# Diffusion over a graph as one matrix polynomial, with the first norm, two attention rows and some broadcasts moved

## What was changed

The polynomial in the 256x256 matrices is now formed first, with one division by row_sum left out: with B = `linked` and R = diag(1/row_sum), `inner = w2*R*B + w3*R*B*R*B` and `reach = w0*R^-1 + w1*B + B*inner`, which takes two products of 256x256, and `reach` is multiplied once with the hidden rows. The other terms of the sum, x and the mix, are scaled by row_sum instead (the mix through degree^2 in its variance), and the norm behind it takes `EPS*row_sum^2`; ScalarE and GpSimd take over the scaling of the mix and its addition. The diff, cut to its core:

```diff
 # GpSimd
             roots(0)
-            then(nc.gpsimd.memset(ones[:, :], 1.0))
-            then(nc.gpsimd.affine_select(out=before[:, :], ...))
-            then(nc.gpsimd.memset(pick[:, :, :].bitcast(f32), 0.0))
-            fill(pick[:, :, :], 0, [[-1, 2 * H], [0, P]], 1)
-            then(nc.gpsimd.memset(spread[:, :, :, :].bitcast(f32), 0.0))
-            fill(spread[:, :, :, :], 0, [[-2, 8], [-1, 2], [0, FF]], 1)
             then(nc.gpsimd.memset(headmask[:, :, :], 0.0))
...
             pool.wait_ge(small_in, SMALLS)
+            then(nc.gpsimd.memset(ones[:, :], 1.0))
+            then(nc.gpsimd.affine_select(out=before[:, :], ...))
...
-            roots(1)
+            for t in range(T):
+                pool.wait_ge(var_ready, T + t + 1)
+                nc.gpsimd.tensor_tensor(rstd[:, t:t + 1], veps[:, t:t + 1], minus_half[:, t:t + 1], ALU.pow)\
+                    .then_inc(rstd_ready, 1)
+                pool.wait_ge(mix_scaled, t + 1)
+                nc.gpsimd.tensor_tensor(mixed[:, t, :], mixed[:, t, :], x_rows[:, t, :], ALU.add).then_inc(mix_ready, 1)
             roots(2)
+            pool.wait_ge(masks_ready, 1)
+            then(nc.gpsimd.memset(spread[:, :, :, :].bitcast(f32), 0.0))
+            fill(spread[:, :, :, :], 0, [[-2, 8], [-1, 2], [0, FF]], 1)
+            then(nc.gpsimd.memset(pick[:, :, :].bitcast(f32), 0.0))
+            nc.gpsimd.affine_select(out=pick[:, :, :], ...).then_inc(selectors_ready, 1)
 # ScalarE
-            steps_part(0, 8)
             xT_part(0, 0)
+            act.wait_ge(turn_ready, 1)
-            steps_part(8, 20)
+            steps_part(0, 20)
...
-            for t in range(T):
-                act.wait_ge(hr_ready, t + 1)
-                copy(cur_hi[:, 0, t, :], hr[:, t, :]).then_inc(cur_rounded, 1)
             yT_part(0, (4, 5))
+            walk_high()
             copy(count[:, :, :], ...).then_inc(count_ready, 1)
-            diffuse(0, (2, 7))
-            diffuse(1, (3, 4))
+            inner_high()
+            for t in range(T):
+                act.wait_ge(centred_ready, t + 1)
+                act.wait_ge(rstd_ready, T + t + 1)
+                nc.scalar.activation(mixed[:, t, :], mixed[:, t, :], ACT.Copy, scale=rstd[:, t:t + 1]).then_inc(mix_scaled, 1)
             xT_part(1, 4)
+            act.wait_ge(waT_full, 1)
+            copy(waT, bank[0][0:2 * H, :]).then_inc(waT_ready, 1)
 # VectorE
+            for t in range(T):
+                norm_rows(0, xn[:, t, :], xa[:, t, :], t)
             dve.wait_ge(edges_in, 32)
             go(V.tensor_copy(edges[:, :, :], edges_i[:, :, :]))
...
+            xT_part(0, 1)
...
-            for t in range(T):
-                norm_rows(0, xn[:, t, :], xa[:, t, :], t)
-            xT_part(0, 1)
...
+            for t in range(T):
+                go(V.tensor_scalar(reach[:, t, :], linked[:, t, :].bitcast(f32), diffusion[:, 1:2], None, ALU.mult))
+            for t in range(T):
+                go(V.tensor_scalar(inner[:, t, :], linked[:, t, :].bitcast(f32), degree_w[:, 0, t:t + 1], None, ALU.mult))
+            for t in range(T):
+                sl = reach[:, t, t * P:(t + 1) * P]
+                go(V.scalar_tensor_tensor(sl, ident[:, :], row_sum_w[:, t:t + 1], sl, ALU.mult, ALU.add))
+            for t in range(T):
+                dve.wait_ge(walk_rounded, t + 1)
+                V.scalar_tensor_tensor(walk_lo[:, t, :], linked[:, t, :].bitcast(f32), degree[:, t:t + 1],
+                                       walk_hi[:, t, :].bitcast(f32), ALU.mult, ALU.subtract).then_inc(walk_ready, 1)
+            for t in range(T):
+                go(V.tensor_scalar(x_rows[:, t, :], xa[:, t, :], row_sum[:, t:t + 1], None, ALU.mult))
+            for t in range(T):
+                dve.wait_ge(twice_full, T)
+                V.scalar_tensor_tensor(inner[:, t, :], bank[2][:, t * N:(t + 1) * N], degree_w[:, 1, t:t + 1],
+                                       inner[:, t, :], ALU.mult, ALU.add).then_inc(inner_made, 1)
+            for t in range(T):
+                V.tensor_tensor(inner_lo[:, t, :], inner[:, t, :], inner_hi[:, t, :].bitcast(f32), ALU.subtract)\
+                    .then_inc(inner_ready, 1)
             mixture(0)
-            diffuse(0)
+            for t in range(T):
+                dve.wait_ge(inner_full, T)
+                V.tensor_tensor(reach[:, t, :], bank[7][:, t * N:(t + 1) * N], reach[:, t, :], ALU.add)\
+                    .then_inc(reach_ready, 1)
             mixture(1)
-            diffuse(1)
+            summed_rows(0)
+            variance(2, 0, xb[:, 0, :], eps_row_sum[:, 0:1])
+            summed_rows(1)
+            variance(2, 1, xb[:, 1, :], eps_row_sum[:, 1:2])
             norm_rows(2, xn[:, 0, :], xb[:, 0, :], 0)
             norm_rows(2, xn[:, 1, :], xb[:, 1, :], 1)
 # TensorE
-            attn_out("out0", 0).then_inc(o_full, 1)
+            attn_out("out0", 0, range(0, 2))
             pe.wait_ge(linked_ready, 2)
-            pe.wait_ge(cur_ready, 2)
-            diffuse(0, (2, 7))
-            attn_out("out0", 1).then_inc(o_full, 1)
+            pe.wait_ge(walk_ready, 2)
+            linked_times(2, walk_hi, walk_lo, twice_full)
+            attn_out("out0", 0, range(2, C)).then_inc(o_full, 1)
+            attn_out("out0", 1, range(0, 2))
+            pe.wait_ge(inner_ready, 2)
+            linked_times(7, inner_hi, inner_lo, inner_full)
+            attn_out("out0", 1, range(2, C)).then_inc(o_full, 1)
+            pe.wait_ge(reach_ready, 2)
+            for t in range(T):
+                product(bank[2 + t][:, :], lambda s: reach[:, s, t * P:(t + 1) * P], lambda s: hr[:, s, :], T)\
+                    .then_inc(reached_full, 1)
-            diffuse(1, (3, 4))
-            attention_weights(1, 6, 1)
-            idle_turns(5, 9)
-            diffuse(2, (2, 7))
-            attention_weights(0, 6, 0)
-            idle_turns(5, 7)
-            attention_weights(0, 6, 1)
-            idle_turns(5, 7)
-            attention_weights(0, 6, 2)
-            idle_turns(5, 3)
+            for m in range(C):
+                ins = mm(bank[0][0:2 * H, :], attblk[:, m, :], w1t.at(m), start=m == 0, stop=m == C - 1)
+            ins.then_inc(waT_full, 1)
             xT_made(1, xn, (4, 5), (0,))
-            attention_weights(0, 6, 3).then_inc(wa_full, 1)
-            idle_turns(5, 12)
             xT_made(1, xn, (4, 5), (1,))
-            logits(6, 0, 1, (0,))
-            idle_turns(2, 5)
-            logits(6, 0, 1, (1,))
+            logits(7, 0, 1, (0,))
+            pe.wait_ge(waT_ready, 1)
+            for kc in range(C):
+                ins = nc.tensor.transpose(bank[6][:, kc * A2:kc * A2 + 2 * H], waT[:, kc * P:(kc + 1) * P], ...)
+            ins.then_inc(wa_full, 1)
+            logits(7, 0, 1, (1,))
...
+            pe.wait_ge(selectors_ready, 1)
             gate_spread(0, (4, 5, 7, 6))
...
             xT_made(2, xn, (4, 1), (1,))
-            attention_weights(1, 7, 3).then_inc(wa_full, 1)
+            attention_weights(7, 1)
+            attention_weights(7, 3).then_inc(wa_full, 1)
...
-            for j in range(4):
+            for j in range(2):
                 broadcast(PAIR[j], 2 * j, alT_hi, alT_lo, src_full)
+            rows_split("q1", bank[5][:, :], 0, (2, 3)).then_inc(q_full, 1)
+            broadcast(PAIR[2], 4, alT_hi, alT_lo, src_full)
+            rows_split("gat1", bank[3][:, :], 1, (0,))
+            broadcast(PAIR[3], 6, alT_hi, alT_lo, src_full)
+            rows_split("gat1", bank[3][:, :], 1, (1,))
             node_terms(0, 4)
-            rows_split("q1", bank[5][:, :], 0, (2, 3)).then_inc(q_full, 1)
-            rows_split("gat1", bank[3][:, :], 1).then_inc(hx_full, 1)
+            rows_split("gat1", bank[3][:, :], 1, (2, 3)).then_inc(hx_full, 1)
```

More of the change, by code:

```diff
@@ L129, in gps_two_layers @@
         qT = ekT
+        waT = ekT[0:2 * H, 0:2, :].rearrange("p c n -> p (c n)")
         with nc.sbuf_tensor("xT_hi", [P, C, N], f32r) as xT_hi:
@@ L140, in gps_two_layers, with square @@
         high = [b[:, i, t * D:(t + 1) * D] for b in (both_hi, both_lo) for i in range(2) for t in range(T)]
[L141 to L144, removed]
+        def square(b, i):
+            return b[:, i, 0:T * N].rearrange("p (t n) -> p t n", t=T)
+        walk_hi, walk_lo = square(both_hi, 0), square(both_lo, 0)
+        inner_hi, inner_lo = square(both_hi, 1), square(both_lo, 1)
+        reach = xn[:, 0, :].rearrange("p (t n) -> p t n", t=T)
+        x_rows = sb("x_rows", [P, T, D])
+        b_down1 = x_rows[0:EXPERTS[1], 0, :]
         mixed = v
@@ L149, in gps_two_layers @@
         far = sb("far", [P, T, N])
+        inner = far
         iota_i = far[:, 0, :].bitcast(i32)
@@ L154, in gps_two_layers @@
         g_a = hr
-        g_b = diffused
+        g_b = x_rows
         x1g = xn
@@ L178, in gps_two_layers @@
         qsum = sb("qsum", [P, T, H])
-        degree = sb("degree", [P, T])
-        degree_w = sb("degree_w", [P, STEPS, T])
+        degrees = sb("degrees", [P, 8, T])
```

(120 more changed lines are left out.)

56 lines of the change are left out of this document (26 added, 30 removed).

## What the kernel has to compute

```python
xn = layernorm(x)
# layer 0, graph part: STEPS = 3, w = diffusion_weights
h = xn @ W + b
adj = symmetric 0/1 adjacency of the 8192 edges, plus eye(N)
row_sum = adj.sum(axis=1, keepdims=True)
adj = adj / maximum(row_sum, 1.0)
out, cur = w[0] * h, h
for i in range(3):
    cur = adj @ cur
    out = out + w[i + 1] * cur
gnn = relu(out)
# layer 0, mix: attention without a score matrix, then a norm
o = attention(xn) @ w_out.T
mix = (o - mean(o)) * rsqrt(var(o) + EPS) * gamma
x = x + gnn + mix
x = x + top2_experts(layernorm(x))        # w_gating, w1, w2
# layer 1, graph part: two attention convolutions, of which the first is
h1 = (layernorm(x) @ W1).reshape(n, 8, 64)
alpha_s, alpha_d = einsum(h1, a_src1), einsum(h1, a_dst1)
logits = leaky_relu(alpha_s[src] + alpha_d[dst], 0.2)
# softmax over the edges of each target, weighted sum of h1; then mix and experts again
```

## Baseline

| | us |
|---|---|
| median of 3 runs (range) | 212.05 (211.38 to 212.07) |
| time of the profiled execution | 212.06 |
| its span in the profile | 210.3 |
| TensorE busy | 202.8 (96%) |
| TensorE weight loads busy | 143.5 |
| VectorE busy | 147.2 (70%) |
| ScalarE busy | 69.7 |
| GpSimd busy | 28.5 |
| mean granted TensorE clock | 0.991 |

### One profiled run, no edit

How to read it: one execution, slowest core, us unless ns; L and a number is a source line. 1 busy time by engine, 2 the same in 40 slices (tenths; PEclk the granted TensorE clock), 3 DMA queues, 4 the chain that set the end, 5 groups by cost and what they waited for, 6 DMA issues and landing times.

```text
span 210.3 us, 2933 instructions
## 1 busy us (share of the span) xinstructions
PE 202.8 (96%) x1012; PEld 143.5 (68%) x1012; DVE 147.2 (70%) x425; ACT 69.7 (33%) x162; POOL 28.5 (14%) x42
## 2 busy tenths in 40 slices
PE   6899999999999999999999999999989999999993
PEld 4786465577567999874456878889874464688741
DVE  3899999977899562249553867996973788936302
ACT  2703866234220102126022049970355212104200
POOL 3870010000110100000117038000200011110000
PEclk9999999999999999999999799999999999999999
DMA  6998999975032140009100000000009100000002
GB/s 201 350 383 268 265 406 414 409 284 188 13 86 115 34 168 0 3 14 313 72 0 0 3 2 0 0 3 0 0 27 323 52 0 0 0 5 0 0 0 100
DMA packets 8957, 23.65 MB, mean 112 GB/s; under 512 B 2408, under 2 KB 2408, under 8 KB 8944
## 3 DMA queue, kind: packets, MB, share of 16 engines
q1 hardware_dynamic: 8656, 23.42, 31.2%
q10 hardware_dynamic: 288, 0.07, 0.1%
HBM read 22.95 MB, written 0.52 MB: 112 GB/s over the span
## 4 chain that ended last, share of the span: by engine, by line
PE 86%; DVE 10%; DMA 1%; issue 1%; POOL 0%; DVEq 0%
PE bank L1225 13%; PE bank L1251 12%; PE bank L1343 10%; PE bank L1355 10%; PE bank L1300 7%; PE bank L1262 4%; PE bank L1399 3%; PE bank L1306 3%; PE bank L1367 3%; DVE ring L838 3%; PE bank L1413 3%; PE bank L1239 2%; PE bank L1368 2%; PE bank L1369 2%; PE bank L1307 2%; DVE ring L841 2%
## 5 line engine op out<-in xcount | busy, mean ns | idle before, releaser
L317 POOL TENSOR_TENSOR rstd<-veps,minus_half 128x1 f32<-128x1 f32 x14 | 8.5, 610 | 130.6 <-DVE veps L605 107.6
L1251 PE MATMUL bank<-raw,xT 128*128 128x512 f32 x56 | 25.0, 595 | 0.0
L1343 PE MATMUL bank<-xT,raw 128*128 128x256 f32 x96 | 22.6, 385 | 0.0
L1355 PE MATMUL bank<-raw,ring 128*128 128x512 f32 x48 | 21.4, 594 | 0.0
L838 DVE TENSOR_SCALAR ring<-iota_bf,edges,radix 128x128 bf16<-128x128 bf16 x64 | 19.4, 336 | 0.0
L1343 PEld LDWEIGHTS bank<-xT,raw 128*128 128x128 f32 x96 | 17.6, 190 | 2.4
L1251 PEld LDWEIGHTS bank<-raw,xT 128*128 128x128 f32 x56 | 10.2, 190 | 11.1 <-issue 11.0
L1399 PE MATMUL bank<-iota_bf 128*128 128x256 bf16 x112 | 15.9, 294 | 1.7 <-DVE iota_bf L814 1.7
L1355 PEld LDWEIGHTS bank<-raw,ring 128*128 128x128 f32 x48 | 8.9, 190 | 10.0 <-issue 9.9
L1262 PE MATMUL bank<-xT,raw 128*128 128x256 f32 x64 | 15.0, 385 | 0.2 <-issue 0.2
L420 ACT ACTIVATE ring<-iota_bf,turn 128x256 bf16<-128x256 bf16 x32 | 13.3, 499 | 5.1 <-DVE turn L823 3.2
(11 more groups left out here) (268 smaller groups left out, 388.7 us busy)
## 6 DMA issues: line engine op xcount, KB each, us to landing
raw<-in_up SPq DMA_DIRECT2D x6, 512.0 KB, 9.7
raw<-in_down SPq DMA_DIRECT2D x6, 512.0 KB, 13.9
raw<-in_k SPq DMA_DIRECT2D x4, 512.0 KB, 4.8
raw<-in_q SPq DMA_DIRECT2D x4, 512.0 KB, 5.7
raw<-in_v SPq DMA_DIRECT2D x4, 512.0 KB, 7.1
raw<-in_out SPq DMA_DIRECT2D x4, 512.0 KB, 5.8
raw<-in_gat SPq DMA_DIRECT2D x4, 512.0 KB, 9.4
raw<-in_gnn SPq DMA_DIRECT2D x2, 512.0 KB, 10.9
```

Of the source, the lines that this page charges most:

```text
L1251: ins = mm(bank[banks[t]][:, :], xT_at(c, t), w.at(c), start=c == 0, stop=c == C - 1)
L1343: ins = mm(half(m // 2, m % 2), w.at(c, m * P, (m + 1) * P), xT_at(c), start=c == 0, stop=c == C - 1)
L1355: ins = mm(dst, hid[:, m, cols], w.at(m), start=m == 0 and not opened, stop=m == k - 1)
```

## Expected

TensorE was taken to bound the stretch the change acts on, busy from 20 us on. Sum: 212.05 - 1.3 (front) - 5.0 (diffusion stage) + 0.7 (attention group) - 0.7 (clock) = 205.7 us, range 202.6 to 209.3.

## On the chip

The edit saved 1.2% of the run time.

The changed kernel takes 209.20 us (median of 4 executions, 207.73 to 209.69) against 212.03 us before (211.38 to 212.07). The ratio is 0.9876, 95% interval 0.9846 to 0.9907, so the change made the kernel faster, by 2.8 us in the medians (2.0 to 3.3 us by the interval); 6.3 us had been forecast.

A forecast was written before the change was run, and what follows sets the result against it.

The forecast's parts named there:

- the gain of the stage: Diffusion stage, first output product to first expert product, 24.4 us before: idle turns and the 3.9 us wait go, 5.0 us gained.
- one wait of 3.9 us: Between two diffusion steps: the chain leaves TensorE only once, for 3.9 us, while VectorE normalises and splits; this wait goes.
- 18.5 us of products: New diffusion stage: TensorE's output, rounded and reach products, attention rows, transposes and logits sum to 18.5 us.
- 0.9 us of waits: New diffusion stage: 0.9 us of new waits added for the walk's low part and the second norm.
- the fall behind the broadcasts: Broadcasts between products may prevent the 3.4 us fall of TensorE's clock; worth 1.7 us, counted at 0.7 us gained.
- its way to end slower: TensorE idles about 4 us before the transposes, its clock falls over the expert products, 7 us become 11; 214 us; slower 0.04.
- The front: Start of kernel: first product 0.7 us sooner and one-hots no longer holding the counts back, 1.3 us gained in all.
- The moved attention group: Behind the third transposition: one attention group of 0.8 us moves there and no longer hides, 0.7 us lost.

The follow-up runs named there:

- The front alone: Kernel before with only the first norm moved ahead of the edge preparation and GpSimd's selector fills behind the gate masks; 210.79 us, ratio 0.9962.

## Review

### Why the prediction was right or wrong

The main cause of the gain is the diffusion stage, from the first output product to the first expert product: 24.44 us before, 19.61 us after. With this part of the change alone, on the front of the kernel before, it measured 19.68 us. What set its length before was VectorE's chain of rounding, accumulating and normalising between three dependent steps. The window of the old stage (length, then busy time of TensorE, its weight loads, VectorE, ScalarE and GpSimd; clock, DMA share, GB/s) reads:

```profile
51.20:75.70 24.50, 24.14 (x149) 18.57 (x149) 19.55 (x41) 4.00 (x8) 2.20 (x4) 1.00 0.31 103
```

VectorE was busy 19.55 us of the stage, and is 13.3 us after. With the 43 idle turns of the old stage taken out of the kernel before, the stage did not shorten; it took 25.46 us, and from 60.0 to 72.1 us one VectorE instruction followed the other. About 2.3 us of that length came from the lower clock at its end, so at full clock it would have been about 23.2 us, an estimate: the turns had for the most part filled time, and their removal accounts for at most 1.3 of the 4.8 us. TensorE's own work is no smaller than before. Of its 24.14 busy us the turns took about 4.76 us (0.11 us each in the chain), which leaves 19.4 us, an estimate, against 19.5 us after. The gain is that VectorE's chain is shorter and that the output products now stand beside it. How much of it is due to fewer steps and how much to the new order of the output products was not tested.

The prediction had the direction and the gain of the stage right, 5.0 us forecast and 4.83 us measured, but not its limit and not its terms. It took TensorE to bound the stage before, with one wait of 3.9 us; in those 3.9 us TensorE was idle for only 0.36 us, and the rest were products, an attention group and turns. Of the new stage it forecast 18.5 us of products and 0.9 us of waits. TensorE was busy for 19.5 us and idle for 0.12 us: the gate logits took 2.05 us instead of 1.6 us, four small transposes of the attention rows 0.35 us, the output products 7.05 us instead of 6.9 us, and the waits did not come. That the sum met the stage within 0.2 us is in part luck. Its total of 6.3 us failed elsewhere:

- **A fall of the clock over the expert products was put at nothing.** This is the largest step that failed. The sum counted the clock only as 0.7 us gained, for the fall behind the broadcasts that might go. In the two profiled executions that fall is gone, but one of the same size stands over the expert products: 8.69 us instead of 7.00 us, 1.69 us lost. The prediction had this only as its way to end slower, with 4 us of idle time ahead of it. No such idle time was needed: TensorE was busy 7.88 of the 8 us up to 70 us. In those microseconds come the product that holds 16 columns, transposes, and logits of 16 moved columns, with no idle turns between them. Which of these brings the fall is open. With 17 idle turns put back between transposes and logits the experts took 7.00 us, but so they did in one execution without any turns, when only the broadcasts were put back in one run. With the attention rows back in their old form (16 columns moved past each loaded tile, no turns between), the fall began at 65.7 us and lasted 10 us, and the kernel took 210.4 us; all ten of its executions had a mean clock of 0.984 or less.
- **Whether a fall comes differs between executions of one kernel.** Of the changed kernel's four, three had a mean clock of 0.991 or 0.992 (spans 206.4 to 206.8 us) and one 0.998 (205.1 us). The kernel before had 210.0 to 211.1 us at 0.991 or 0.992 and 209.3 to 209.7 us at 0.998 or 0.999. So at like clock the change shortened the span by 3.2 us or more, in the profiled pair by 3.5 us.
- **Spreading the broadcasts was counted as free.** It costs at each change between a 16-row broadcast and a 128-row product: the first product takes 0.43 us instead of 0.23 us, the first broadcast 0.31 us instead of 0.12 us. The stretch from the first `gat1` product behind the third norm to `k1` was 10.15 us before, with a fall in it, and is 9.75 us after, without one; with the broadcasts in one run again and no fall it took 9.08 us. So the fall that went was worth 1.07 us there, not 1.7 us, the spreading cost 0.67 us, and 0.40 us were left of the 0.7 us forecast. The whole kernel took 207.99 us then, the lowest of all, though its interval overlaps the changed kernel's. The Trainium skill, TensorEngine Tiling (Array Packing), section Key Properties, says that a change of tiling mode drains the engine; these 0.2 us steps agree with that, as does the same 0.43 us behind products that hold only 16 columns, though the rows do not name a mode, and no run here separates a drain from another cost of the change.
- **The front gave 0.97 us, forecast 1.3 us.** The first product started at 9.00 instead of 9.21 us, not 0.7 us sooner: VectorE's edge preparation had lain in the time it waits for GpSimd's power, so the second tile's norm moved from 7.09 to 6.91 us only. The rest came from the one-hots, whose pairs fell from 2.23 to 0.53 us once GpSimd no longer worked beside them. The Trainium skill, SBUF — State Buffer, section SBUF: two separate sides, says that GpSimd and VectorE share a port pair and that whichever takes it first, of a GpSimd instruction and certain forms of VectorE's, locks the other out until it ends; the trace agrees, as the pair of one-hots that began at 9.45 us ended at 11.68 us, just behind the 2.10 us fill that began at 9.51 us. The front alone, put into the kernel before, was 0.8 us faster by the ratio of all executions (1.0 us in the medians).
- **The moved attention group cost 0.74 us, forecast 0.7 us.** Right. Not foreseen were 0.36 us ahead of the third norm, where the transposes and the norm follow VectorE's low parts, which come behind 0.88 us of new scaling of the rows.
- **Time outside the span, 1.1 us, was in no term.** The profiled execution's time is 1.76 us longer than its span before and 2.89 us after, 1.1 us that no row shows. It is no single execution: in all four of the changed kernel the difference was 2.6 to 2.9 us, in the kernel before and with the front alone always 1.7 to 1.8 us. With the diffusion part in the kernel it was never under 2.0 us and up to 3.5 us; in one of the four executions without the turns it was 2.3 us. What lies in it is open. It is the second largest part of the miss.

The sum of the trace, in the order front, stage, experts, ahead of the third norm, moved group, broadcasts, behind `k1`: -0.97 - 4.83 + 1.69 + 0.36 + 0.74 - 0.40 - 0.1 = -3.5 us of span (210.3 to 206.8); with 1.1 us outside it, -2.4 us in the profiled executions, and -2.8 us in the medians.

Open stays what exactly brings a fall in one execution and not in the next. That spreading the broadcasts removed the one behind them isn't shown: none of the three traces with spread broadcasts has a fall there (in one a fall ends 0.1 us ahead of it), but one of the five with them in one run has none either, and two of four executions of that kernel had no fall at all.

### What to carry to other kernels

Where idle products stand between dependent steps, first look whether another engine's chain sets the stage: here their removal alone made the kernel 4.4 us slower, with 13.7 us at the lower clock in its trace instead of 3.4 us, while multiplying out the polynomial in the small matrix took 4.8 us off the stage. Where narrow products come to lie side by side or fillers are dropped ahead of a dense stretch, give a fall of the clock over that stretch a term in the sum, whether or not there is idle time: here it took back a third of the stage's gain. Broadcasts from few rows are cheaper in one run (9.08 against 9.75 us), if no fall follows them, and GpSimd's constant fills belong where VectorE has little to do.

### What the runs showed that was not expected

The clock fell in a stretch in which TensorE had no gap at all: busy 4.00 of 4.00 us (62 to 66 us, attention rows in the old form), and at its lower level from 65.7 us on. What preceded were narrow products, 16 columns moved per loaded tile.

The mean granted clock of an execution tells how long it was at the lower level, but not in how many falls. Twice the missing part of the clock times the span gives 3.3 us at 0.992 and 6.7 us at 0.984, where the traces show one and two falls of 3.4 us; but the 0.975 of the kernel with the attention rows in their old form is one long fall of 10.3 us. What a fall costs depends on where it comes: 1.69 us over the expert products, but 1.07 us behind the broadcasts, where TensorE waits otherwise. In the kernel before, executions at 1.000 had spans of 209.1 to 209.2 us and most at 0.992 about 210.1 us, 0.9 to 1.0 us apart.

A change between 16-row and 128-row products costs 0.2 us in each direction, at full clock.
